# A four-layer graph and expert network: routed blocks of 256 and 128 slots in alternation, and a reciprocal in six pieces

## The chip, the cores and the metric

The kernel runs on one core of one Trainium2 chip. The metric is the device time of one execution in microseconds (us). Three runs of the kernel before gave 1815.20, 1812.18 and 1809.31 us, a median of 1812.18. The profile is of a further execution that took 1809.96 us; its span from first to last instruction is 1807.9 us.

## The reference, cut to what matters

`x` holds 1354 rows of 256 numbers. Four layers follow one another; each is a graph step (a product with the 1354 x 1354 matrix `adj` or something derived from it) and a feed-forward step. Three of the feed-forward steps (`f0`, `f1` and `f3` in the kernel) route every row to the best two of eight experts. What is left out below does not touch the change.

```python
x = x + L0_gnn(layernorm(x), adj)
x = x + L0_ffn(layernorm(x))       # f0: 8 experts, hidden width 512
x = x + L1_gnn(layernorm(x), adj)  # divides by sqrt of a count per column of adj
x = x + L1_ffn(layernorm(x))       # f1: 8 experts, hidden 1024, and two shared ones
x = x + L2_gnn(layernorm(x), adj)
x = x + L2_ffn(layernorm(x))       # a state-space scan and two dense experts
x = x + L3_gnn(layernorm(x), adj, adj)
x = x + L3_ffn(layernorm(x))       # f3: 8 experts, hidden 1024

# one routed step (f1; f0 and f3 differ in the gates and in which gelu):
probs = softmax(t @ gate_w.T + gate_b)
top_v, top_i = top_k(probs, 2)
cw = zeros_like(probs).at[arange(T)[:, None], top_i].add(top_v)
hr = gelu(einsum('td,efd->etf', t, rw1) + rb1[:, None, :])
oe = einsum('etf,edf->etd', hr, rw2) + rb2[:, None, :]
routed = einsum('etd,te->td', oe, cw)

# L1_gnn, the part whose column counts the change touches:
head = (adj > 0) / maximum(sqrt(sum(head * head, axis=-1, keepdims=True)), EPS)
inc = adj + head
out = (inc @ cur) / sum(inc, axis=-1, keepdims=True)
```

## The kernel before, in words

Rows lie in 11 tiles of 128 (`NT`). In a routed step every row has two places, 2816 in all (`SLOTS` = 22 tiles). The rows of one expert are collected into blocks of 256 slots (`BLK`), two halves of 128 (`HALVES`). Every expert's last block is filled up, so 18 blocks (`NB`) hold any routing, 36 halves (`NHB`). Which expert a block belongs to is computed on the chip (`ek`), and so are the row numbers that it gathers (`gi`) and scatters to (`zi`).

The routing is a row of small VectorE instructions: `route_a` (gates, the rank of each expert, L1409 to L1429), `route_b` (running counts from a matmul, first slot of each expert, slot of each row, one-hot matrices; L1436 to L1473), a product on TensorE (L702) that turns "row to slot" into "slot to row", and `route_c` (L1478 to L1485). Nearly each instruction waits for the one before. In f0 and f3 nothing else is at hand then; in f1 the routing stands between parts of the dense shared expert `da`.

A block k then goes through the engines like this. SyncE (SP) loads the expert's weights in pieces of 512 KB, four a block in f1 and f3 (pieces 0 and 1 for the first layer, 2 and 3 for the second) and two in f0. Each goes into one of four staging buffers and is issued once VectorE has split the piece that lay there before (L462). A piece is split into a high f16 part, by ScalarE (L1043; for piece 3 by GpSimd, POOL, L590), and a low one, by VectorE (L1380). Ahead of the first piece of a block SP issues two loads of biases (L453, L454), which wait until the outputs of four blocks earlier are out. POOL gathers the block's rows by indirect DMA, one of 128 rows for each half (L571), four blocks ahead, and scatters its outputs, one for each half (L578). TensorE (PE) turns the rows (`turn`, L714), and ScalarE and VectorE split the result (L1067, L1490).

PE's order is written out: turn(k+1), first_layer(k) (L728: for each of 8 hidden tiles, 4 in f0, six f16 matmuls with 256 columns), second_layer(k-1) (L744: per half 24 matmuls, 12 in f0). ScalarE's turn k begins when second_layer(k-2) is done: it makes the high parts of pieces 0 and 1 of block k+1, the split of its rows, the activations of block k (L1102), their high parts (L1080), and the high part of piece 2 of block k. VectorE's turn k makes the low parts of the same things in that order, and between the low parts of pieces 2 and 3 and after them takes the outputs of block k-1 out of PSUM (L1511). Weights and hidden values lie in two slots, by k odd or even.

In f0, VectorE does other work after its turns (`beside_f0`): after turn 3 `head_norms`, a maximum and a reciprocal of the counts for 1354 columns (L1687, L1688), and after turns 12 to 17 the first blocks of the next matrix.

Of the kernel before, what the change touches and what calls it, by code (L numbers as in the profile page):

```python
# [12 lines left out]
P = 128  # L13
N = 1354
# [23 lines left out]
def rows(t):  # L38
# [7 lines left out]

BLK = 256
HALVES = BLK // P
TOKENS = NT * P
SLOTS = 2 * NT  # L50
NB = (2 * TOKENS + 8 * (BLK - 1)) // BLK
NHB = NB * HALVES
PER_E = -(-TOKENS // BLK)
# [7 lines left out]
    ("f0", NB * 2, NB * HALVES),  # L61
# [3 lines left out]
    ("f1", NB * 4, NB * HALVES),  # L65
# [9 lines left out]
    ("f3", NB * 4, NB * HALVES),  # L75
# [86 lines left out]
def build(nc, a, out):  # L162
    ctx = ExitStack()
    with ctx:
# [18 lines left out]
        zd = {k: nc.dram_tensor(f"zd_{k}", (SLOTS * P + NHB * P, D), F32, kind="Internal").ap() for k in ROUTED}  # L183
# [26 lines left out]
        gi = sbi("gi", [P, NHB])  # L210
        zi = sbi("zi", [P, NHB])
# [43 lines left out]
        def row_buffers(ap, n):  # L255
# [4 lines left out]
                   "f1": row_buffers(work[:, 4096:5120], 4) + row_buffers(V, 4),  # L260
# [19 lines left out]
        iota_hb = dsp[:, 128:128 + NHB]  # L280
        spill = dsp[:, 164:164 + NHB]
        pid1 = dsp[:, 200:201]
        c_no = dsp[:, 201:201 + SLOTS]
        k_no = dsp[:, 223:223 + NB]
        thr = dsp[:, 241:241 + PER_E]
        reset = dsp[:, 247:247 + 8 * NT]
        quad_bias = dsp[:, 335:335 + len(QUADS)]
# [3 lines left out]
        A16 = xT[:, 1408:1408 + SLOTS * NHB // 2].bitcast(F16).rearrange("p (c h) -> p c h", c=SLOTS)  # L291
        AB16 = xT[:, 1804:1804 + SLOTS * NHB].bitcast(F16).rearrange("p (c h) -> p c h", c=SLOTS)
# [150 lines left out]
        def _(sp):  # L443
# [45 lines left out]
            def load_rows(stage_):  # L489

                sp.wait_ge(h_split, PAIR0[stage_] + NB * FB[stage_] // 2)
                for n in range(YB):
                    sp.wait_ge(z_out[n], DMA * (HALVES * (BLOCK0[stage_] + NB) // YB))
# [1573 lines left out]
```

## Time and profile before

| | |
|---|---|
| Median of three runs | 1812.18 us |
| Profiled execution, its time / its span | 1809.96 / 1807.9 us |
| PE busy | 1448.8 us (80%) |
| VectorE (DVE) busy | 1313.9 us (73%) |
| ScalarE (ACT) busy | 796.7 us (44%) |
| GpSimd (POOL) busy | 626.5 us (35%) |
| Bytes moved by DMA | 174.05 MB |
| f0, block loop | from about 184 to 322 us |
| f1, block loop | from about 488 to 693 us |
| f3, block loop | from about 1577 to 1781 us |

The shares of busy time are means over stages with different limits, so each stage has to be read by itself. In the profile's slices TensorE's clock is near full in all three block loops and low in the routing ahead of f0 and f3. In the rows below, a line starts with the start and the length in us, then come engine, line of the kernel, operation, tile written and tiles read, shape and count; in brackets stands how long the engine had been idle before and what ended that.

### The profile page before, as it was taken

To read this page: it belongs to the slowest core of one execution; us is meant where nothing else is said; L and a number is where in the kernel's file an instruction comes from. 1 tells how busy PE (TensorE), PEld (TensorE's weight loads), DVE (VectorE), ACT (ScalarE), POOL (GpSimd) and SP (SyncE) were. 2 spreads that over 40 slices of the span, in tenths; PEclk is the share of its full clock that TensorE was granted. 3 is DMA by queue.
4 is the path that set the end of the run, shared out by engine and by line. 5 is a ranking of instruction groups with operands and counts; after the bars stand their busy time and mean duration, and the time that the engine had idled before them with its cause. 6 is when DMAs were issued, how large, how long until landed. Compare 5 with 4: busy or idle time off the path is not lost.

```text
span 1807.9 us, 22612 instructions
## 1 busy us (share of the span) xinstructions
PE 1448.8 (80%) x8406; PEld 1055.8 (58%) x8406; DVE 1313.9 (73%) x1881; ACT 796.7 (44%) x1355; POOL 626.5 (35%) x390
## 2 busy tenths in 40 slices
PE   2692688398899999889956878788797998399993
PEld 2582576285778885667422333233566777388883
DVE  6656678867478885676669999999554647578884
ACT  1001667005377776231485545545252112188771
POOL 8003564100267762000004656656000000247762
PEclk7595899698999999999967989999899999599997
DMA  5003576302367773001000000000220000368873
GB/s 219 1 24 91 169 219 205 108 24 62 97 216 261 251 240 125 29 25 39 0 0 0 0 1 0 1 1 0 108 86 18 1 0 23 123 202 260 258 247 118
DMA packets 72729, 174.05 MB, mean 96 GB/s; under 512 B 16898, under 2 KB 38524, under 8 KB 72108
## 3 DMA queue, kind: packets, MB, share of 16 engines
q1 hardware_dynamic: 60716, 132.24, 22.8%
q0 software_dynamic: 11904, 40.37, 6.4%
q8 instruction: 66, 1.08, 0.2%
q14 instruction: 43, 0.35, 0.1%
HBM read 152.71 MB, written 19.87 MB: 95 GB/s over the span
## 4 chain that ended last, share of the span: by engine, by line
PE 50%; DVE 29%; issue 7%; ACT 6%; DMA 5%; POOL 1%; SPq 0%; ACTq 0%; DVEq 0%; POOLq 0%
PE psY L822 13%; DVE work L1839 10%; PE psY L744 10%; PE psH L728 10%; PE psH L771 4%; PE psY L786 3%; PE psY L834 3%; DMA wparts<-in_w 2%; DVE work L1834 2%; DVE x L1540 2%; DVE xn L1350 1%; PE psH L899 1%; PE psM L683 1%; ACT xn L1102 1%; PE psH L908 1%
## 5 line engine op out<-in xcount | busy, mean ns | idle before, releaser
L636 POOL TENSOR_TENSOR work<-work,wparts 128x904 f32<-128x904 f32 x96 | 201.6, 2101 | 237.5 <-DVE work L1839 232.9
L728 PE MATMUL psH<-V,wparts 128*128 128x256 f16 x2160 | 251.7, 276 | 20.1 <-DVE wparts L1380 12.1
L744 PE MATMUL psY<-wparts,work 128*128 128x256 f16 x2160 | 246.3, 274 | 18.9 <-DVE wparts L1380 18.5
L728 PEld LDWEIGHTS psH<-V,wparts 128*128 128x128 f16 x2160 | 211.0, 98 | 53.7 <-DVE wparts L1380 13.9
L744 PEld LDWEIGHTS psY<-wparts,work 128*128 128x128 f16 x2160 | 210.8, 98 | 48.4 <-DVE wparts L1380 23.3
L956 PE MATMUL psH<-work,ident 128*128 128x452 f32 x384 | 176.1, 587 | 45.7 <-POOL work L636 31.6
L1839 DVE TENSOR_TENSOR_SCAN work<-psM,carry,work 128x452 f32<-128x452 f32 x192 | 206.3, 1134 | 0.0
L1262 ACT ACTIVATE psM<-adjT,mA 128x452 f32<-128x452 f32 x192 | 123.1, 642 | 152.9 <-DVE work L1839 152.9
L1500 DVE SCALAR_TENSOR_TENSOR work<-xn,work 128x512 f16<-128x512 f32 x180 | 131.6, 759 | 67.5 <-ACT work L1080 67.2
L571 POOL DMA_INDIRECT V<-xd_f,gi x40 | 51.8, 1295 | 340.3 <-DVEq L1485 329.2
L956 PEld LDWEIGHTS psH<-work,ident 128*128 128x128 f32 x384 | 68.7, 197 | 150.1 <-issue 71.5
L1102 ACT ACTIVATE xn<-psH,b 128x256 f32<-128x256 f32 x360 | 146.5, 484 | 17.1 <-PE psH L728 16.5
L1380 DVE SCALAR_TENSOR_TENSOR wparts<-stage,wparts 128x1024 f16<-128x1024 f32 x102 | 123.9, 1220 | 24.0 <-ACT wparts L1043 18.2
L590 POOL TENSOR_SCALAR wparts<-stage 128x1024 f16<-128x1024 f32 x34 | 101.2, 2976 | 93.2 <-DMA stage<-in_w 85.8
L822 PE MATMUL psY<-xn,work 128*128 128x257 f32 (+3 forms) x484 | 108.4, 387 | 30.3 <-DVE xn L1350 28.8
L822 PE MATMUL psY<-V,adjT 128*128 128x256 f32 (+6 forms) x484 | 112.3, 396 | 12.0 <-DVE xT L1927 6.9
L822 PEld LDWEIGHTS psY<-xn,work 128*128 128x128 f32 (+3 forms) x484 | 91.5, 190 | 47.0 <-issue 29.1
L822 PEld LDWEIGHTS psY<-V,adjT 128*128 128x128 f32 (+3 forms) x484 | 94.0, 195 | 29.9 <-DVE xT L1927 7.7
L1080 ACT ACTIVATE work<-xn 128x512 f16<-128x512 f32 x180 | 110.0, 651 | 0.0
L786 PE MATMUL psY<-wparts,work 128*128 128x256 f16 (+1 forms) x792 | 92.4, 278 | 16.0 <-DVE x L1583 16.0
L1043 ACT ACTIVATE wparts<-stage 128x1024 f16<-128x1024 f32 x68 | 72.0, 1068 | 70.1 <-DMA stage<-in_w 59.8
L1012 ACT ACTIVATE std<-var 128x8 f32<-128x8 f32 (+1 forms) x20 | 4.3, 214 | 219.5 <-DVE var L1340 219.5
(283 smaller groups left out, 2440.6 us busy)
## 6 DMA issues: line engine op xcount, KB each, us to landing
stage<-in_w SPq DMA_DIRECT2D x102, 512.0 KB, 5.1
xT<-in_w SPq DMA_DIRECT2D x36, 512.0 KB, 6.8
adjT<-in_w SPq DMA_DIRECT2D x36, 512.0 KB, 6.5
wparts<-in_w SPq DMA_DIRECT2D x18, 512.0 KB, 6.3
adjT<-in_adj SPq DMA_DIRECT2D x11, 677.0 KB, 17.1
adjT<-in_adj POOLq DMA_DIRECT2D x1, 7447.0 KB, 22.1
tmp<-in_b SPq DMA_DIRECT2D x30, 128.0 KB
b<-in_b SPq DMA_DIRECT2D x28, 128.0 KB, 5.0
```

Source lines behind the costliest of these rows:

```text
L636: nc.gpsimd.tensor_tensor(hC[k % 2][:, b, :], hS[k % 2][:, b, :], Cs[k % 4].rearrange("p (o n) -> p o n", o=1).broadcast_to([P, 2, MW]), A ...
L728: last = nc.tensor.matmul(psH[i % H_BANKS][:, f % 2 * BLK:(f % 2 + 1) * BLK], wp[fb][:, ws, 0, wq, (kk * fb + f) * P:(kk * fb + f + 1) * P ...
L744: last = nc.tensor.matmul(psY[y % Y_BANKS][:, 0:D], hB[fb][s][hq][:, f, h * P:(h + 1) * P], wp[fb][:, ws, 1, wq, f * D:(f + 1) * D], start ...
L786: last = nc.tensor.matmul(psY[(y0 + i) % Y_BANKS][0:rows(t), 0:D], hT[fb][(s * NC + c + half) % 2][hq][:, f, n_ * P:n_ * P + rows(t)], wp[ ...
L822: last = nc.tensor.matmul(psY[y % Y_BANKS][0:rows(t), 0:cols], src(j)[0:rows(j), t * P - off:t * P - off + rows(t)], values[0:rows(j), j, ...
L956: last = nc.tensor.matmul(psH[d][:, 0:MW], ident[:, :], hC[k % 2][:, d, :], start=(n == 0), stop=(n == DS - 1))
L1080: nc.scalar.activation(hB[fb][k % 2][0][:, 2 * p:2 * p + 2, :], hraw[:, g % 4, :].rearrange("p (f n) -> p f n", f=2), ACT.Copy, scale=HS). ...
L1102: last = nc.scalar.activation(hraw[:, g % 4, f % 2 * BLK:(f % 2 + 1) * BLK], psH[i % H_BANKS][:, f % 2 * BLK:(f % 2 + 1) * BLK], func, bia ...
L1262: nc.scalar.activation(psA[s % 2][:, 0:MW], delta[:, d, c * MW:(c + 1) * MW], ACT.Exp, scale=mA3[:, n, d:d + 1])\
L1380: stt(lo, staged(stage_, STAGED[q][0]), WS, hi, ALU.mult, ALU.subtract).then_inc(w_split, 1)
L1500: stt(lo, hraw[:, g % 4, :].rearrange("p (f n) -> p f n", f=2), HS, hi, ALU.mult, ALU.subtract).then_inc(h_split, 1)
L1839: nc.vector.tensor_tensor_scan(hS[k % 2][:, d, :], psA[s % 2][:, 0:MW], dBx[k % 2][:, d, :], carry[:, n * DB + d:n * DB + d + 1], ALU.mult ...
```

## The change

Experts are now filled up to a multiple of 128 slots. 29 units of 128 (`NU`) hold any routing. They are done in 18 blocks as before, 11 of which are pairs of units (256 slots) and 7 single units (128 slots). The order is fixed, P for pair and S for single: P P S P S P P S P S P P S P S P P S. Each expert gets a number of pairs, and one single unit where its count of units is odd; single units are numbered from the end of the unit numbers (NU - 1) downward, and so a pair that no expert needs takes the last expert's weights. `UNIT[k]` lists the units of block k, `UW[k]` counts them, `U0[k]` counts the units ahead of block k. Every wait that counted halves now counts units.

The core of the diff (all other edits put `UW`, `U0`, `UNIT` or `NU` in the place of `HALVES` and `NHB`):

```diff
+NU = (2 * TOKENS + 8 * (P - 1)) // P
+PB = 11
+for _c in "PPSPSPPSPSPPSPSPPS":
+    if _c == "P":
+        _b = next(_pairs)
+        UNIT.append((2 * _b, 2 * _b + 1))
+    else:
+        UNIT.append((next(_odd),))
...
-                   "f1": row_buffers(work[:, 4096:5120], 4) + row_buffers(V, 4),
+                   "f1": [xT[:, 2560:2816]] + row_buffers(work[:, 4096:4864], 3) + row_buffers(V, 4),
...
                 gather(stage_, 0)
                 gather(stage_, 1)
+                gather(stage_, 2)
                 if stage_ == "f1":
                     pool.wait_ge(y_done, Y0["da"] + NT + 1)
-                gather(stage_, 2)
                 gather(stage_, 3)
...
                     for f in (2 * p, 2 * p + 1):
                         for kk in range(KD):
                             for wq, xq in parts:
-                                last = nc.tensor.matmul(psH[i % H_BANKS][:, f % 2 * BLK:(f % 2 + 1) * BLK],
+                                last = nc.tensor.matmul(psH[i % H_BANKS][:, f % 2 * w:(f % 2 + 1) * w],
                                                         wp[fb][:, ws, 0, wq, (kk * fb + f) * P:(kk * fb + f + 1) * P],
-                                                        xb[s][xq][:, kk * BLK:(kk + 1) * BLK],
+                                                        xb[s][xq][:, kk * w:(kk + 1) * w],
...
-                for h in range(HALVES):
-                    y = Y0[stage] + k * HALVES + h
+                for h in range(UW[k]):
+                    y = Y0[stage] + U0[k] + h
...
-                own(nc.vector.tensor_reduce(r_nb, used, AX_X, ALU.add))
...
-                own(tt(r_pos, r_start, psM[1][:, 0:88], ALU.add))
+                nc.vector.tensor_reduce(r_u, used, AX_X, ALU.add)
+                own(nc.vector.tensor_reduce(pairs_, used[:, :, 1:PER_E:2], AX_X, ALU.add))
+                own(stt(odd, pairs_, -2.0, r_u, ALU.mult, ALU.add))
...
+                own(tt(r_rank, r_excl, psM[1][:, 0:88], ALU.add))
+                stt(r_d8, r_pre[:, 8:16], -float(P), r_t8, ALU.mult, ALU.add)
+                own(stt(et(r_ge), e88(pairs_), float(BLK), et(r_rank), ALU.mult, ALU.is_le))
+                stt(et(r_pos), e88(r_pre[:, 0:8]), float(BLK), et(r_rank), ALU.mult, ALU.add)
+                own(tt(et(r_ge), et(r_ge), e88(r_d8), ALU.mult))
+                own(tt(r_pos, r_pos, r_ge, ALU.add))
...
-            def head_norms():
+            def head_norms(i):
+                n = nB[:, i * N // 6:(i + 1) * N // 6]
...
             def beside_f0(k):
-                if k == 3:
-                    head_norms()
+                if 3 <= k < 9:
+                    head_norms(k - 3)
```

How the order changes on PE, at the second to fourth block of f1. `psM` rows are `turn`, `psH` rows first_layer, `psY` rows second_layer. Before:

```order
L714 MATMUL psM<-ident,work 128x128 x4
L728 MATMUL psH<-V,wparts 128x256 x48
L744 MATMUL psY<-wparts,work 128x256 x48
L714 MATMUL psM<-ident,work 128x128 x4
L728 MATMUL psH<-V,wparts 128x256 x48
```

Now, the same place:

```order
L740 MATMUL psM<-ident,work 128x128 x4
L754 MATMUL psH<-V,wparts 128x128 x48
L770 MATMUL psY<-wparts,work 128x256 x48
L740 MATMUL psM<-ident,V 128x128 x2
L754 MATMUL psH<-V,wparts 128x256 x48
L770 MATMUL psY<-wparts,work 128x256 x24
```

A single block keeps its 48 first-layer matmuls, with half the columns, and has 24 matmuls in its second layer and 2 transposes. No two singles stand next to each other.

On POOL at the start of f1 (the `xd_f,gi` rows are gathers, the L590 row is the high part of piece 3 of block 0). Before:

```order
L571 DMA V<-xd_f,gi 128x256 [waits xd_out,idx_set]
L571 DMA V<-xd_f,gi 128x256 x3
L571 DMA work<-xd_f,gi 128x256 [waits y_done]
L571 DMA work<-xd_f,gi 128x256 x3
L590 ISA
L590 TENSOR_SCALAR wparts<-stage 128x1024 [waits st_in1]
```

Now:

```order
L595 DMA V<-xd_f,gi 128x256 [waits xd_out,idx_set]
L595 DMA V<-xd_f,gi 128x256 x3
L595 DMA xT<-xd_f,gi 128x256
L595 DMA work<-xd_f,gi 128x256 [waits y_done]
L595 DMA work<-xd_f,gi 128x256
L614 ISA
L614 TENSOR_SCALAR wparts<-stage 128x1024 [waits st_in1]
```

Two gathers instead of four stand between the wait for the end of `da` and the weights.

On VectorE in f0, the end of turn 3 (`V<-V` are the column counts). Before:

```order
L1380 SCALAR_TENSOR_TENSOR wparts<-stage,wparts 128x1024
L1511 SCALAR_TENSOR_TENSOR work<-psY,b 128x256 x2
L1687 TENSOR_SCALAR V<-V 128x1354
L1688 RECIPROCAL V<-V 128x1354
L1380 SCALAR_TENSOR_TENSOR wparts<-stage,wparts 128x1024
```

Now, up to the second piece:

```order
L1408 SCALAR_TENSOR_TENSOR wparts<-stage,wparts 128x1024
L1553 SCALAR_TENSOR_TENSOR work<-psY,b 128x256
L1731 TENSOR_SCALAR V<-V 128x225
L1732 RECIPROCAL V<-V 128x225
L1408 SCALAR_TENSOR_TENSOR wparts<-stage,wparts 128x1024
L1532 SCALAR_TENSOR_TENSOR V<-psM,V 128x512
L1542 SCALAR_TENSOR_TENSOR work<-xn,work 128x2x128 x2
L1408 SCALAR_TENSOR_TENSOR wparts<-wparts 128x1024
L1553 SCALAR_TENSOR_TENSOR work<-psY,b 128x256
L1553 SCALAR_TENSOR_TENSOR wparts<-psY,b 128x256
L1731 TENSOR_SCALAR V<-V 128x226
L1732 RECIPROCAL V<-V 128x226
```

The reciprocal of 1354 columns is now six of 225 or 226, after turns 3 to 8.

## Rows read from the trace of the kernel before

**Rows 1.** Windows: busy us of PE, PEld, DVE, ACT, POOL; clock; DMA share; GB/s.
```profile
500.00:690.00 190.00, 185.05 (x1677) 164.16 (x1676) 153.17 (x187) 144.82 (x272) 132.97 (x80) 0.99 0.74 237
1585.00:1780.00 195.00, 191.58 (x1735) 169.83 (x1734) 154.93 (x192) 150.39 (x284) 124.92 (x78) 0.99 0.70 225
```

**Rows 2.** Timeline of PE in f1, one block.
```profile
578.69 5.42 PE L728 MATMUL psH<-V,wparts 128*128 128x256 f16 x48
583.95 5.40 PE L744 MATMUL psY<-wparts,work 128*128 128x256 f16 x48
589.18 0.60 PE L714 MATMUL psM<-ident,work 128*128 128x128 f32 x4
589.62 5.42 PE L728 MATMUL psH<-V,wparts 128*128 128x256 f16 x48
```

**Rows 3.** Waits in f1, 550 to 680 us: total, times, longest.
```profile
ACT wparts L1043 <- PE psY L744: 25.9, 11, 2.4
```

**Rows 4.** Chain of waits in f0, parts of one round.
```profile
251.34 5.76 DMA wparts<-in_w
258.75 1.46 ACT xn L1102 x4
263.37 0.76 DVE work L1511 x2
265.31 7.20 DMA wparts<-in_w
```

**Rows 5.** Line L702 in f1: ns min/median/max, first and last start.
```profile
L702 PE MATMUL psM<-xT x22: 196/198/198, 461.9 to 462.6; 128*128 128x72 f16 x22
```

**Rows 6.** Timeline of DVE at the start of f3, low part of piece 3.
```profile
1603.01 1.21 DVE L1380 SCALAR_TENSOR_TENSOR wparts<-stage,wparts 128x1024 f16<-128x1024 f32 x1
1623.43 1.21 DVE L1380 SCALAR_TENSOR_TENSOR wparts<-stage,wparts 128x1024 f16<-128x1024 f32 x1
```

**Rows 7.** Timeline of SP (DMA issues) at the start of f3.
```profile
1606.41 0.91 SPq L463 DMA_DIRECT2D adjT<-in_w  x2
```

**Rows 8.** Timeline of ACT at the start of f3.
```profile
1613.22 1.06 ACT L1043 ACTIVATE wparts<-adjT 128x1024 f16<-128x1024 f32 x1 [1.41 <-DMA adjT<-in_w]
1615.88 1.56 ACT L1102 ACTIVATE xn<-psH,b 128x256 f32<-128x256 f32 x4
1619.77 1.20 ACT L1080 ACTIVATE work<-xn 128x512 f16<-128x512 f32 x2
1620.81 1.10 ACT L1043 ACTIVATE wparts<-stage 128x1024 f16<-128x1024 f32 x1
1623.21 1.06 ACT L1043 ACTIVATE wparts<-adjT 128x1024 f16<-128x1024 f32 x1 [1.30 <-DMA adjT<-in_w]
```

**Rows 9.** Timeline of PE in f0: first layers of blocks 4, 7 and 17.
```profile
211.25 2.79 PE L728 MATMUL psH<-V,wparts 128*128 128x256 f16 x24
239.25 2.79 PE L728 MATMUL psH<-V,wparts 128*128 128x256 f16 x24
311.51 2.79 PE L728 MATMUL psH<-V,wparts 128*128 128x256 f16 x24 [0.68 <-DVE wparts L1380]
```

**Rows 10.** Timeline of DVE in f0.
```profile
215.94 8.62 DVE L1688 RECIPROCAL V<-V 128x1354 f32<-128x1354 f32 x1
252.09 1.23 DVE L1380 SCALAR_TENSOR_TENSOR wparts<-stage,wparts 128x1024 f16<-128x1024 f32 x1 [1.95 <-ACT wparts L1043]
```

**Rows 11.** Timeline of PE and DVE in `da` and at the start of f1.
```profile
438.36 0.25 DVE L1451 TENSOR_TENSOR V<-V,psM 128x88 f32<-128x88 f32 x1
440.44 0.98 DVE L1461 TENSOR_TENSOR xT<-dsp,V 128x792 f16<-128x792 f32 x1
455.34 1.89 PE L786 MATMUL psY<-wparts,work 128*128 128x256 f16 x8 [6.48 <-DVE x L1583]
505.76 1.62 PE L744 MATMUL psY<-wparts,work 128*128 128x256 f16 x7 [4.49 <-DVE wparts L1380]
```

**Rows 12.** Timeline of POOL at the start of f1.
```profile
492.44 0.95 POOL L571 DMA_INDIRECT work<-xd_f,gi  x1 [0.30 <-issue]
500.70 3.74 POOL L590 TENSOR_SCALAR wparts<-stage 128x1024 f16<-128x1024 f32 x1 [7.32 <-issue]
```

More of the change, by code:

```diff
@@ L47 @@
 BLK = 256
-HALVES = BLK // P
 TOKENS = NT * P
 SLOTS = 2 * NT
-NB = (2 * TOKENS + 8 * (BLK - 1)) // BLK
-NHB = NB * HALVES
-PER_E = -(-TOKENS // BLK)
+NU = (2 * TOKENS + 8 * (P - 1)) // P
+PB = 11
+assert NU - 2 * PB == 7 and (NU - 8) // 2 < PB and 2 * PB * P <= 2 * TOKENS
+PER_E = -(-TOKENS // P)
+_pairs, _odd = iter(range(PB)), iter(range(2 * PB, NU))
+UNIT = []
+for _c in "PPSPSPPSPSPPSPSPPS":
[4 more added lines that the diff above has]
+        UNIT.append((next(_odd),))
+NB = len(UNIT)
+UW = [len(_b) for _b in UNIT]
+U0 = [sum(UW[:_k]) for _k in range(NB + 1)]
+assert sorted(sum(UNIT, ())) == list(range(NU))
 ROUTED = {"f0": 4, "f1": 8, "f3": 8}
@@ L129 @@
 XG, YB = 4, 4
+GATHERED = [sum(UW[_m % NB] for _m in range(_n % XG, _n + 1, XG)) for _n in range(3 * NB)]
 B_LOAD = {}
@@ L492, in load_rows @@
                 for n in range(YB):
-                    sp.wait_ge(z_out[n], DMA * (HALVES * (BLOCK0[stage_] + NB) // YB))
+                    sp.wait_ge(z_out[n], DMA * len(range(n, UNIT0[stage_] + NU, YB)))
                 for g in (0, 1):
@@ L608, in blocks @@
                     if k >= 2:
-                        for h in range(HALVES):
+                        for h in range(UW[k - 2]):
                             scatter(stage_, k - 2, h)
@@ L614, in blocks @@
                 for k in (NB - 2, NB - 1):
-                    for h in range(HALVES):
+                    for h in range(UW[k]):
                         scatter(stage_, k, h)
@@ L736, in second_layer @@
                 pe.wait_ge(w_split, Q[stage, k, PIECES[stage] - 1] + 1)
[L737 to L738 removed]
+                for h in range(UW[k]):
+                    y = Y0[stage] + U0[k] + h
                     pe.wait_ge(y_used, y + 1)
@@ new lines, in route_b @@
+                nc.vector.tensor_reduce(r_u, used, AX_X, ALU.add)
+                own(nc.vector.tensor_reduce(pairs_, used[:, :, 1:PER_E:2], AX_X, ALU.add))
+                own(stt(odd, pairs_, -2.0, r_u, ALU.mult, ALU.add))
+                ahead = r_64.rearrange("p (s e f) -> p s e f", s=2, e=8)
+                two = (lambda v: v.rearrange("p (s e) -> p s e", s=2))
+                own(tt(ahead, before[:, :].rearrange("p (e f) -> p e f", e=8).unsqueeze(1).broadcast_to([P, 2, 8, 8]),
+                       two(r_ps).unsqueeze(2).broadcast_to([P, 2, 8, 8]), ALU.mult))
@@ new lines, in route_b @@
+                own(nc.vector.tensor_reduce(two(r_pre), ahead, AX_X, ALU.add))
+                own(tt(r_end, r_pre, r_ps, ALU.add))
+                past = r_ek.rearrange("p (s k e) -> p s k e", s=2, e=8)
+                own(tt(past, k_no.unsqueeze(3).broadcast_to([P, 2, NB, 8]), two(r_end).unsqueeze(2).broadcast_to([P, 2, NB, 8]),
+                       ALU.is_ge))
+                own(nc.vector.tensor_reduce(r_ekf.rearrange("p (s k) -> p s k", s=2), past, AX_X, ALU.add))
+                stt(ek[:, :], r_ekf[:, 0:NB], 7.0, r_ekf[:, NB:2 * NB], ALU.min, ALU.min).then_inc(ek_set, 1)
@@ L1521, in blocks @@
                         weights_lo(stage_, k, i)
-                        if k and half > 1:
+                        if k and half > 1 and i - half < UW[k - 1]:
                             output(k - 1, i - half)
                     if k and half == 1:
-                        for h in range(HALVES):
+                        for h in range(UW[k - 1]):
                             output(k - 1, h)
@@ L1528, in blocks @@
                         beside(k)
-                for h in range(HALVES):
+                for h in range(UW[NB - 1]):
                     output(NB - 1, h)
```

148 lines of the change are left out of this document (75 added, 73 removed).

## The prediction

> **What bounds the kernel now.** I read the windows of the block loops first. In f1 and f3 PE is busy 185 of 190 and 192 of 195 us at a granted clock of 0.99, while DVE, ACT and POOL have 19 to 36% to spare and DMA is busy 70 to 74% of the time [rows 1]. The timeline shows PE without a gap: 5.26 us of first layer, 5.23 of second layer, 0.44 of transposes, so a block every 10.93 us [rows 2]. ACT begins each turn only when PE has finished a second layer, and loses 25.9 / 11 = 2.4 us a block to that [rows 3]. So f1 and f3 are bound by PE columns, with the weights about 2.4 us ahead. f0 is different: its chain of waits goes through weight transfers, ACT and VectorE's outputs, not through PE [rows 4].
>
> **What the change takes from PE in f1 and f3.** A single block has half the second layer (5.23 / 2 = 2.61 us less) and half the transposes (0.22 less). Its first layer keeps 48 matmuls, each with 128 columns in place of 256. No row shows f16 matmuls of 128 columns at full clock. From below: half of 5.26 / 48 = 109.6 ns is 55; from above: no gain, 109.6. The nearest row is line L702, 72 columns with a 128x128 weight load each, 22 of which start within 0.7 us, 33 ns apart [rows 5]. A straight line between 33 ns at 72 and 109.6 at 256 columns gives 57 ns at 128, which I take: 48 x 57 = 2.7 us, 2.54 less. A single block then costs PE 10.93 - 2.61 - 0.22 - 2.54 = 5.56 us, and the mean over 11 pairs and 7 singles is (11 x 10.93 + 7 x 5.56) / 18 = 8.84 us. PE alone gives 7 x 5.37 = 37.6 us a stage.
>
> The Trainium skill speaks against this: TensorE: Matmul & The Clock Gate, section Back-to-back issue gap, says that in a real stream of weight loads and matmuls one of 128 columns takes about 81 ns, not the 56 of an isolated one. The 33 ns at 72 columns [rows 5], with a weight load for each, are hard to bring together with such a floor. By 81 ns a single block would cost 6.7 us and the mean of PE would be 9.3, still under the pace found next, so that the sum would stay.
>
> **What takes part of it back.** Each block still needs four weight pieces of 512 KB, single or not. How fast the weight path runs when PE doesn't hold it can be read at the start of f3, where ACT waits for DMA, not for PE. One round there takes two blocks. The low part of piece 3 ends at 1603.01 + 1.21 = 1604.22 [rows 6]. SP then does the biases and issues first-layer pieces at 1606.41, 2.2 us later [rows 7]. ACT starts on them at 1613.22, 6.8 us later, and goes on to the high part of piece 2, which ends at 1621.91, 8.7 us later [rows 8]. Piece 3's low part of that turn ends at 1623.43 + 1.21 = 1624.64, 2.7 us later [rows 6]. That is 20.4 us, 10.2 a block; ACT's two starts that DMA ended, at 1613.22 and 1623.21, are 10.0 apart [rows 8].
>
> In a round whose block is single, eight activations and four high parts shrink. ACT's pitch is 0.60 us at 512 columns (1.20 for two) and 1.06 to 1.10 at 1024, so about 0.9 ns a column: 8 x 128 and 4 x 256 columns are 1.84 us. A single block behind it takes 0.23 off the row split, one ahead of it some 0.3 off the outputs that SP's biases wait for. With 7 of 18 blocks single the mean round is 20.4 - 2.4 x 7/18 = 19.5 us, **9.75 us a block**. Transfer times I leave as in that stretch: a single block moves fewer rows, but weights come closer together. This pace lies between PE's 8.84 (weights never late) and, if transfers take 1.5 us longer in each round, 10.5.
>
> So over the 17 blocks behind the first, the weights take back 17 x (9.75 - 8.84) = 15.5 us. In f1 the present lead of 2.4 us is used up first: 37.6 - 15.5 + 2.4 = 24.5 us gained. f3 starts without a lead: 22.1. What is late next is the high and low parts of the weights; PE will wait ahead of L754 and L770. The pairs next to each other (10.93 us on PE) don't wait, they only recover lateness. DVE's total falls too, and POOL's gathers and scatters go from 36 to 29 each.
>
> **f0.** First layers of blocks 7 and 17 are 72.26 us apart, 7.23 a block; blocks 4 and 7 are 28.0 apart where three blocks should take 21.7 [rows 9]. The difference of 6.3 us is what the reciprocal of 8.62 us costs behind turn 3 [rows 10]. In six pieces with its maximum each is about 1.6 us, beside idle time of VectorE ahead of the next turn of 1.95 us where the row stands. I cost the pieces at nothing; what hides them is that wait for ACT. Where it is shorter they could cost up to 3 us together. The piece of 6.3 goes.
> The round of f0 takes 13.97 us for two blocks, from one weight transfer to the second next [rows 4]. With a single block its activations (pitch 0.39, four of them in 1.46) shrink by 4 x 128 columns and the last high part by 256, 0.7 us; the next row split by 0.23; an output of 0.38 falls away. 8 rounds x 7/18 x 1.3 = 4.0 us gained. PE's shorter blocks are worth nothing there, since PE waits already.
>
> **Start of f1.** PE waits 4.49 us for the weights of block 0's second layer [rows 11], which POOL makes 7.32 us after its last gather for a reason that the profile doesn't show [rows 12]. Two of the four gathers in front go; each takes 0.95 + 0.30. If POOL's delay follows the gathers, that is 2.5 us earlier, if it has a cause of its own, 0. I take 2.5, since the instruction follows the gather in program order.
>
> **Routing.** `route_b` has 7 more small instructions; an 88-wide one takes 0.25 us, and the one-hot instruction of 0.98 us loses 7 of 36 columns, 0.19, and two after it shrink alike [rows 11]. Four of the new ones are not waited for. Between 0 and 7 x 0.25 = 1.75, I take 1.0 us. It is on the path in all three stages: in f1 too, as PE waits 6.48 us in `da` for outputs that VectorE does after the routing [rows 11]. Three times 1.0 is 3.0 us lost.
>
> **Sum.** -24.5 - 22.1 - 6.3 - 4.0 - 2.5 + 3.0 = -56.4 us. From the profiled execution's 1809.96 that is 1753.6. It lies 2.2 us below the median of the runs, so I expect **1755 us** as a median, 57 below 1812.18.
>
> **Rivals.**
> *PE keeps its pace.* Weights run ahead while two pairs follow each other, and nothing is late: 2 x 37.6 = 75.2 in place of 46.6, 1727 us. For it: PE has gaps nowhere in f1 now, and the present lead of 2.4 us a block. Against it: the free pace of 10.2 us at the start of f3 is slower than 8.84, and only 0.45 us a block of that goes with the singles. By the rule of 81 ns this rival would come to about 1743.
>
> *Transfers stretch.* Weights, gathers and scatters come closer and take 1.5 us longer: pace 10.5, 17 x 1.66 = 28.2 given back in each stage, 11.8 and 9.4 gained, sum -31, 1781 us. For it: DMA is busy 74% at 10.93 us a block [rows 1], and all of it grows denser. In the Trainium skill, DMA: Bandwidth & Descriptors, section Issuing engines are not separate DMA queues, transfers of SP and POOL run on the same 16 engines and interleave; no row here tells whose transfer held up whose. Against it: the free stretch of f3 was as dense, and singles move 0.26 MB less.
>
> *A matmul of 128 columns costs as much as one of 256.* Then a single block takes PE 8.1 us, the mean is 9.83, just over the pace of the weights: 7 x 2.83 = 19.8 us a stage, sum -49, 1763 us. Against it: the 33 ns at 72 columns [rows 5].
>
> *Slower: the first-layer pieces land too late.* The place is the transfer between SP's issue and ACT's high part, 6.8 us now. Each 2 us more make a block 1 us longer. At 10.1 us the round is 22.8, 11.4 a block, and all gains are gone; at 11 us the blocks take 11.85, and the kernel 1827 us. For it: only that four pieces must pass per block, whatever its size. Against it: bytes fall, and PE's present pace would be missed with half the columns gone in seven blocks.
>
> **How the numbers follow.** The forecast has 0.62 (its own range 1745 to 1766, from pace 9.5 to 10.0 and the small terms), PE's pace 0.13, stretched transfers 0.15, costly matmuls 0.07, slower or nothing 0.03. The range of 1732 to 1780 leaves out the fastest part of the first rival and the last one. Differences under 0.3% (5.4 us) can't be told from none in this kernel. Faster by more: 0.95; within: 0.03; slower: 0.02.
>
> **What would show it.** Right: in f1 and f3 single and pair first layers of about 2.7 and 5.3 us, PE waiting for wparts ahead of them for about 0.9 us a block, ACT's wait for PE nearly gone and its wait for DMA in its place, about 18 x 9.75 = 175 us for the 18 blocks of a stage in place of 197; in f0 no gap after block 4. Wrong: PE busy without gaps (the first rival), landing times well over 6.8 us (the second), first layers of single blocks at 4 us or more (the third). The forecast fails if the weight path at the start of f3 isn't the same path that binds later.

## The result, and the profile after

The changed kernel took 1766.36 us (median of four runs, 1765.95 to 1769.64) against 1811.64 for the kernel before on the same chip: a ratio of 0.9755, 95% interval 0.9738 to 0.9772. That is 45 us faster, where 57 was forecast; the time lies inside the range, 11 us above the predicted value and at the upper edge of the band of 1745 to 1766 that the forecast kept for itself. The profiled execution took 1766.2 us, its span is 1764.4.

The windows of the three block loops, from block 2 to block 16 in f1 and f3 (start and end; length; busy us and instructions of PE, PEld, DVE, ACT, POOL; clock; DMA share; GB/s):

```profile
182.80:310.60 127.80, 93.50 (x834) 77.40 (x834) 97.54 (x140) 82.33 (x162) 58.07 (x50) 0.94 0.62 194
502.30:642.80 140.50, 126.19 (x1247) 111.58 (x1246) 116.29 (x147) 106.86 (x224) 92.47 (x57) 0.96 0.82 263
1573.00:1715.00 142.00, 125.73 (x1247) 111.32 (x1245) 116.80 (x149) 105.58 (x221) 95.46 (x57) 0.98 0.81 261
```

PE, gapless before [rows 2], is now idle for a tenth of f1 and f3, and no engine is busy all the time. 140.5 / 14 is 10.03 us a block in f1, 142.0 / 14 is 10.14 in f3, in place of 10.93. Who waits now, in f1 from 502 to 643 us (total, times, longest):

```profile
POOL wparts L614 <- DMA stage<-in_w: 40.3, 14, 6.2
ACT wparts L1069 <- DMA xT<-in_w: 36.0, 25, 3.5
PE psY L770 <- DVE wparts L1408: 14.0, 6, 3.9
```

ACT's wait for PE [rows 3] has gone; a wait for weight transfers stands in its place, and PE waits behind it, 14.0 us in the 14 blocks. PE's timeline in f1 answers to [rows 2]:

```profile
502.34 2.86 PE L754 MATMUL psH<-V,wparts 128*128 128x128 f16 x48
505.04 5.40 PE L770 MATMUL psY<-wparts,work 128*128 128x256 f16 x48
510.49 5.42 PE L754 MATMUL psH<-V,wparts 128*128 128x256 f16 x48
515.75 2.78 PE L770 MATMUL psY<-wparts,work 128*128 128x256 f16 x24
518.80 2.86 PE L754 MATMUL psH<-V,wparts 128*128 128x128 f16 x48
524.94 7.08 PE L770 MATMUL psY<-wparts,work 128*128 128x256 f16 x48 [3.27 <-DVE wparts L1408]
```

A single block's first layer takes 505.04 - 502.34 = 2.70 us, its second 2.78. At 524.94 PE has waited 3.3 us for the low part of a weight piece; the layer then runs in 7.08 us in place of 5.40.

### The profile page after: what moved, and what is told of

The parts are those of the page before. It is cut to its first block, busy times and chain, and to the rows that moved or that the text cites. A ratio compares the mean times of both kernels' runs of the same rounds, so it can differ in the third digit from the quotient of the medians.

```text
span 1764.4 us, 21640 instructions
## 1 busy us (share of the span) xinstructions
PE 1363.0 (77%) x7944; PEld 978.7 (55%) x7944; DVE 1293.2 (73%) x1891; ACT 760.8 (43%) x1355; POOL 579.7 (33%) x348
## 4 chain that ended last, share of the span: by engine, by line
PE 34%; DVE 33%; DMA 11%; issue 9%; ACT 9%; POOL 2%; SPq 1%; DVEq 0%; ACTq 0%; POOLq 0%
PE psY L848 13%; DVE work L1883 11%; PE psY L812 4%; PE psH L797 4%; DMA stage<-in_w 4%; PE psY L860 3%; DMA xT<-in_w 3%; PE psY L770 3%; ACT xn L1130 2%; DVE wparts L1408 2%; PE psH L754 2%; DVE work L1878 2%; DMA adjT<-in_w 2%; DVE x L1582 2%; DVE xn L1378 1%
## 5 line engine op out<-in xcount | busy, mean ns | idle before, releaser
L770 PE MATMUL psY<-wparts,work 128*128 128x256 f16 x1740 | 211.3, 283 | 51.0 <-DVE wparts L1408 48.8
L754 PE MATMUL psH<-V,wparts 128*128 128x256 f16 (+1 forms) x2160 | 207.3, 255 | 25.4 <-DVE wparts L1408 16.0
L770 PEld LDWEIGHTS psY<-wparts,work 128*128 128x128 f16 x1740 | 174.0, 101 | 83.0 <-DVE wparts L1408 57.4
L754 PEld LDWEIGHTS psH<-V,wparts 128*128 128x128 f16 x2160 | 178.7, 98 | 49.5 <-DVE wparts L1408 18.9
L595 POOL DMA_INDIRECT V<-xd_f,gi x32 | 40.9, 1277 | 339.3 <-DVEq L1527 330.7
L1542 DVE SCALAR_TENSOR_TENSOR work<-xn,work 128x512 f16<-128x512 f32 (+1 forms) x180 | 115.3, 671 | 45.6 <-ACT work L1106 45.4
L1408 DVE SCALAR_TENSOR_TENSOR wparts<-stage,wparts 128x1024 f16<-128x1024 f32 x102 | 127.7, 1257 | 24.4 <-ACT wparts L1069 18.1
L1130 ACT ACTIVATE xn<-psH,b 128x256 f32<-128x256 f32 (+1 forms) x360 | 133.0, 456 | 1.7 <-PE psH L754 1.6
L1106 ACT ACTIVATE work<-xn 128x512 f16<-128x512 f32 (+1 forms) x180 | 97.7, 590 | 0.0
```

Source lines behind the costliest of these rows:

```text
L754: last = nc.tensor.matmul(psH[i % H_BANKS][:, f % 2 * w:(f % 2 + 1) * w], wp[fb][:, ws, 0, wq, (kk * fb + f) * P:(kk * fb + f + 1) * P], x ...
L770: last = nc.tensor.matmul(psY[y % Y_BANKS][:, 0:D], hB[fb][s][hq][:, f, h * P:(h + 1) * P], wp[fb][:, ws, 1, wq, f * D:(f + 1) * D], start ...
L1130: last = nc.scalar.activation(hraw[:, g % 4, f % 2 * w:(f % 2 + 1) * w], psH[i % H_BANKS][:, f % 2 * w:(f % 2 + 1) * w], func, bias=b1[:, ...
L1408: stt(lo, staged(stage_, STAGED[q][0]), WS, hi, ALU.mult, ALU.subtract).then_inc(w_split, 1)
L1542: stt(lo, hraw[:, g % 4, 0:2 * UW[k] * P].rearrange("p (f n) -> p f n", f=2), HS, hi, ALU.mult, ALU.subtract).then_inc(h_split, 1)
```

## The experiments

The question was why a block takes 10.03 to 10.14 us where the prediction had 9.75. The theories, as the expectations name them: **A** (later **R**): a first-layer piece is loaded again only when its one staging buffer has been split, and that round of landing, splitting and issuing sets the pace. **B** (later **T**): the 16 DMA engines, busy 0.8 of their time, are the bound. **C**: PE's columns and its low clock after waits. The kernel before, measured anew beside each batch of runs, had medians of 1808.88 to 1811.64 us, so a difference of 3 us between two experiments tells little. The round that A speaks of, in f1 of the changed kernel; first SP's issues, then ACT's high part of the piece, then VectorE's low part:

```profile
567.44 0.93 SPq L487 DMA_DIRECT2D xT<-in_w  x2
574.41 1.06 ACT L1069 ACTIVATE wparts<-xT 128x1024 f16<-128x1024 f32 x1 [2.02 <-DMA xT<-in_w]
575.50 1.22 DVE L1408 SCALAR_TENSOR_TENSOR wparts<-xT,wparts 128x1024 f16<-128x1024 f32 x1 [0.39 <-ACT wparts L1069]
576.24 0.33 SPq L477 DMA_DIRECT2D b<-in_b  x1
576.75 0.35 SPq L478 DMA_DIRECT2D b<-in_b  x1
577.29 1.70 SPq L487 DMA_DIRECT2D xT<-in_w  x2
```

567.44 to 577.29 is 9.85 us: 7.0 to ACT's start, 1.1, 1.2, and 0.6 until SP, which issues two bias loads ahead of the piece, gets to it. SP's own waits in the window of f3 (total, times, longest) are all for a split:

```profile
SPq L487 <- DVE wparts L1408: 87.8, 35, 5.9
```

**1. Biases behind the pieces.**

```diff
-                    if i == 0:
-                        chosen.append(sp.value_load(ek[0:1, k:k + 1], min_val=0, max_val=7))
-                        if k >= B_SLOTS:
-                            sp.wait_ge(y_used, Y_BANKS + Y0[stage_] + U0[k - B_SLOTS + 1])
...
-                        load_biases(stage_, k, chosen[k])
...
                     load_piece(stage_, k, chosen[k], i)
+                    if i == PIECES[stage_] // 2 - 1:
+                        if k >= B_SLOTS:
+                            sp.wait_ge(y_used, Y_BANKS + Y0[stage_] + U0[k - B_SLOTS + 1])
...
+                        load_biases(stage_, k, chosen[k])
+                        if k + 1 < NB:
+                            chosen.append(sp.value_load(ek[0:1, k + 1:k + 2], min_val=0, max_val=7))
```

> The changed kernel with SP's two bias loads and its read of the next block's expert moved behind the first-layer pieces. Theory A (the pace of 10.0 to 10.1 us a block is the round of a first-layer staging buffer: landing 7, high part 1.1, low part 1.2, SP's issue): SP's issue now follows the end of the low part by 0.55 to 0.75 us with the biases between; without them about 0.2, so 0.35 to 0.55 less per block in f1 and f3, 34 x 0.45 = 15 us, about 1751 us. Theory B (the 16 DMA engines, busy 0.82, are the bound; an earlier issue lands no earlier): within 4 us of 1766. Theory C (PE's columns and its low clock after waits set the pace): within 4 us of 1766.

Measured: 1744.78 us, 0.964 of before (0.9621 to 0.9659), 21.6 below the changed kernel. The size looks like A's and a half, but the place is another. f1, f3 and f0 in that run:

```profile
485.80:623.30 137.50, 126.06 (x1247) 112.02 (x1245) 111.91 (x146) 106.71 (x223) 94.85 (x56) 0.96 0.81 265
1555.90:1694.60 138.70, 125.17 (x1247) 111.28 (x1245) 114.43 (x149) 106.90 (x224) 97.12 (x57) 0.98 0.82 267
182.00:293.10 111.10, 91.94 (x834) 77.40 (x834) 95.75 (x140) 83.57 (x162) 59.62 (x51) 0.94 0.70 226
```

9.82 and 9.91 us a block in f1 and f3 are 0.2 less each, 6 us over these windows together. Runs of the same code differ by as much: f1 with this edit took 9.59 and 9.62 in experiments 3 and 9, f1 without it 10.07, 10.23 and 10.28 in 7, 8 and 11. Over all of these the edit is worth some 0.5 us a block in f1, as A has it, and 0.2 in f3. f0 fell by far more, from 127.8 to 111.1. What SP waited for in f0 of the changed kernel says why:

```profile
SPq L477 <- DVE work L1553: 29.7, 6, 6.9
SPq L477 <- DVE wparts L1553: 29.1, 8, 5.2
SPq L487 <- DVE wparts L1408: 18.6, 3, 10.4
```

58.8 of 77.4 us are not waits for a staging buffer but for an output of four blocks before, which frees the slot of the biases. The weights of the next block stood behind that wait in SP's queue.

**2. The same edit in the kernel before.** Same diff, in its code.

> The kernel before with the biases and the read of the expert behind the first-layer pieces. If the bias edit acts through SP's wait for outputs in f0 and the weight path, and not through the singles: f0 loses 10 to 16 us (SP waits 65 us for outputs there), f1 nothing (PE has no gap), f3 0 to 3: about 1797 us. If it works only together with the blocks of 128: within 4 us of 1809.

Measured: 1792.77 us, 0.9907 (0.9886 to 0.9929). Its f0 and f1:

```profile
182.10:305.70 123.60, 108.79 (x932) 93.57 (x932) 103.47 (x137) 91.82 (x162) 80.85 (x66) 0.93 0.69 219
496.60:660.10 163.50, 163.50 (x1498) 146.26 (x1496) 135.54 (x166) 127.59 (x240) 118.07 (x72) 1.00 0.77 251
```

f0 takes 123.6 us; before it is 137.0, from 184.7 to 321.7. f1 keeps 163.5 / 15 = 10.9 a block, PE without a gap, and f3 keeps its 203 us. So SP's wait held f0 before the change too, and an earlier issue is worth nothing where PE binds.

**3. In f0 one place later still.** As experiment 1, and f0's biases of block k+1 stand behind the second-layer piece of block k.

```diff
+                    u = k + (stage_ == "f0" and k + i > 0)
-                    if i == PIECES[stage_] // 2 - 1:
+                    if i == PIECES[stage_] - 1 if u > k else i == PIECES[stage_] // 2 - 1:
...
-                        load_biases(stage_, k, chosen[k])
+                            load_biases(stage_, u, chosen[u])
```

> As the run with the biases behind the first-layer pieces, and in f0 a block's biases are loaded one place later still: behind the second-layer piece of the block before. In that run f0 fell from 127.8 to 112.4 us, since SP's wait for an output of four blocks before (it frees the bias slot) no longer stands ahead of a first-layer piece; it still stands ahead of a second-layer piece, 39.5 us in all in f0. Theory: SP's wait for outputs still holds transfers in f0; one block later the output is long there: 4 to 10 us less, about 1738 us. Rival: f0 is now set by the chain of ACT and VectorE (6.2 us a block): within 3 us of 1745. f1 and f3 are as in that run.

Measured: 1741.01 us, 0.9625 (0.9602 to 0.9648). SP's waits for outputs in f0 shrink to nothing:

```profile
SPq L487 <- DVE wparts L1412: 58.6, 26, 10.1
SPq L477 <- DVE wparts L1557: 2.4, 6, 0.8
SPq L477 <- DVE work L1557: 0.9, 3, 0.3
```

f0 takes 108.7 us, 2.4 less than in experiment 1 (the 112.4 of the expectation counts a stretch behind the last layer), which is what the rival allowed and less than the theory did: with its waits for outputs nearly gone, SP waits for staging buffers. That f0 is then set by the chain through its splits fits this, but no run tests it.

**4. Half of each first-layer piece.** This kernel leaves out half of the columns of pieces 0 and 1 in f1 and f3.

```diff
+                n_ = PIECE // 2 if stage_ in ("f1", "f3") and i < 2 and u > 1 else PIECE
-                sp.dma_start(staged(stage_, b), w[:, o_:o_ + PIECE]).then_inc(st_in[b], DMA)
+                sp.dma_start(staged(stage_, b)[:, 0:n_], w[:, o_:o_ + n_]).then_inc(st_in[b], DMA)
```

> The changed kernel, but in f1 and f3 each first-layer piece behind block 1 loads only half of its columns (256 KB in place of 512; the other half of the buffer keeps old values). Everything else is issued as before. Theory A: landing falls from 7 us by the transfer of 512 KB at about 260 GB/s, 2 us; the round falls to 8 us, PE becomes the bound at about 8.9 us a block: 34 x 1.15 = 39 us less, about 1727 us. Theory B: a quarter of the bytes goes, pace 10.1 x 0.77 = 7.8, below PE: the same 1727. Theory C: within 5 us of 1766. It prices the transfers, it does not part A from B.

Measured: 1748.76 us, 0.9668 (0.9651 to 0.9685); 130.5 / 14 = 9.32 us a block in f1, 131.8 / 14 = 9.41 in f3. Theory C falls. A and B forecast 39 us, more than twice the 17.6 that came. The transfers did shorten, in f1 of the changed kernel and of this one (count, size, us to landing):

```profile
xT<-in_w SPq DMA_DIRECT2D x28, 512.0 KB, 7.3
```

```profile
xT<-in_w SPq DMA_DIRECT2D x28, 256.0 KB, 4.9
```

2.4 us less of landing, yet 0.7 us less a block. That fits if only the single blocks gain: these 14 turns are 8 pairs and 6 singles, and with the pairs at PE's 10.93 the singles took (140.4 - 87.4) / 6 = 8.8 us and now take 7.2.

**5. The singles together at the end.**

```diff
-for _c in "PPSPSPPSPSPPSPSPPS":
+for _c in "PPSPPPPPPPPPSSSSSS":
```

> The changed kernel with the order PPSPPPPPPPPPSSSSSS: the singles stand together at the end. Theories A and B: where pairs follow each other PE binds at 10.9 us a block, in the run of singles the weights bind. If singles there take 9.0 us (20.4 - 2.4 = 18.0 a round), f1 and f3 take 11 x 10.93 + 7 x 9.0 = 183 each, about 1 to 3 us more than the 181 to 182 now: about 1770 us. If singles take 10.0 us like the mean now (the transfers alone bind), 190 each: about 1783 us. Theory C (PE): singles at 5.6 to 6.5 us each, 160 to 166 per stage, about 1730 us.

Measured: 1768.08 us, 0.9774 (0.975 to 0.9798), the lower of the two values that A and B allowed; C falls again. PE in f1, two first layers in the run of pairs, then the first and last single of the other run:

```profile
537.96 5.42 PE L754 MATMUL psH<-V,wparts 128*128 128x256 f16 x48
581.68 5.42 PE L754 MATMUL psH<-V,wparts 128*128 128x256 f16 x48
603.11 2.86 PE L754 MATMUL psH<-V,wparts 128*128 128x128 f16 x48
645.12 2.85 PE L754 MATMUL psH<-V,wparts 128*128 128x128 f16 x48
```

Pairs: 43.72 / 4 = 10.93, PE's own pace. Singles: 42.01 / 5 = 8.40 (in f3 8.91), weights' pace; PE needs 5.56. Weighted for the 14 turns these give 9.85 and 10.06 us a block, against 10.03 and 10.14 in the changed kernel. So the alternation hardly averages anything: on the whole a pair costs what PE needs and a single what the weights need, in either order.

**6. Every single's first layer twice.**

```diff
-                        for kk in range(KD):
+                        for kk in list(range(KD)) * (2 if UW[k] == 1 and stage != "f0" else 1):
```

The second pass begins the sum anew, so the output stays what it is, not doubled as the expectation has it.

> The changed kernel, but in f1 and f3 every matmul of a single block's first layer is issued twice into the same sum, so that such a first layer takes PE 5.4 us in place of 2.7, as a pair's does (that layer's result of these blocks is doubled). Theories A and B: PE waits 14 us for weights in f1 anyway, and 7 x 2.7 = 19 us more PE work per stage takes that cover up: mean of PE (11 x 10.93 + 7 x 8.3) / 18 = 9.9 against a pace of 10.05: 0 to +8 us in all. Theory C: 2 x 19 = +38 us, about 1804.

Measured: 1779.53 us, 0.9824 (0.9796 to 0.9852). f1 and f3:

```profile
500.60:640.40 139.80, 137.26 (x1534) 125.75 (x1532) 113.62 (x144) 104.82 (x218) 92.83 (x56) 1.00 0.82 259
1580.50:1724.50 144.00, 138.06 (x1535) 125.67 (x1534) 113.38 (x145) 103.58 (x217) 94.89 (x56) 1.00 0.78 254
```

9.99 us a block in f1 (10.03 without the extra work) and 10.29 in f3 (10.14), though PE issues 288 more matmuls in each window. The clock is 1.00 throughout, so the low clock behind PE's waits isn't what sets the pace either. Behind block 16, where no more weights are to come for the stage, the extra matmuls do show: the loops' ends take 4.7 us more in f1 and 3.3 in f3. As wholes f1's loop takes 4.1 us more and f3's 6.3. The total is 13 us up, over the 0 to 8 that A and B allowed and far under C's 38; f0 was 3.9 us shorter in this profile, and the rest lies in stages that the two kernels share.

**7. Piece 3's high part on ACT.** The trace offered one more candidate: piece 3's buffer makes a round of its own through POOL.

```diff
-        _by = "pool" if _s in ROUTED and _n == 4 and _i == _n - 1 else "act"
+        _by = "act"
...
```

In the rest of the edit POOL's step for piece 3 goes, and ACT's turn takes it in behind piece 2.

> The changed kernel with the high part of weight piece 3 made by ACT (1.1 us) in place of POOL (2.8 us), biases as they were. Theory P (the round of piece 3's buffer, landing 4.8, POOL 2.8, low part 1.2, SP's issue, is what a single block waits for: PE's 14 us of waits in f1 stand ahead of second layers): its round falls by 1.7 us, singles' turns by 1 to 1.7, f1 and f3 by 7 to 12 us each: about 1748 us. Theory X (the round of the first-layer pieces binds): ACT has 1.1 us more between two turns of first-layer pieces, nothing else moves: 0 to +15 us, 1766 to 1780.

Measured: 1763.82, 1768.04 and 1775.61 us in three executions, on record as 0.9786 (0.9752 to 0.982); a fourth took 2660 us, for which no trace speaks. 10.07 us a block in f1, 9.96 in f3, where theory P wanted 0.4 to 0.7 us a block less in both. It falls: POOL's 2.8 us are hidden.

**8. Eight staging buffers in f3.** In f3 the tile of the adjacency matrix is free; six pieces can stage there, eight in all.

```diff
-BUFFERS = {"f0": 4, "da": 2, "f1": 4, "dz": 2, "f2": 2, "f3": 4}
+BUFFERS = {"f0": 4, "da": 2, "f1": 4, "dz": 2, "f2": 2, "f3": 8}
...
-                      "f3": adjT[:, 0:2 * PIECE]}
+                      "f3": adjT[:, 0:6 * PIECE]}
```

> The changed kernel with eight staging buffers in f3 in place of four (the six wide ones in the tile of the adjacency matrix, which is free there); f1 and f0 stay as they are and serve as controls. Theory R (each first-layer piece is loaded again only when its one buffer has been split; a round of landing 7, high 1.1, low 1.2 and SP's issue leaves no lead for the singles, whose turn it holds at 8.4 to 9.1 us): with a second buffer per piece the weights run ahead during the pairs, f3 goes from 10.14 to about 9.0 us a block, 14 to 20 us less, about 1749 us. Theory T (the 16 DMA engines, at 0.8 of their time, are the bound): more transfers in flight land later each, pace within 0.2 us of 10.1, about 1765 us.

Measured: 1756.44 us, 0.9709 (0.969 to 0.9728). f1, the control, and f3:

```profile
503.00:646.20 143.20, 127.75 (x1246) 112.59 (x1244) 114.67 (x146) 107.55 (x224) 95.80 (x57) 0.95 0.79 259
1577.50:1705.40 127.90, 122.91 (x1246) 110.46 (x1244) 115.18 (x147) 105.09 (x222) 88.85 (x54) 0.99 0.82 274
```

f3 goes from 10.14 to 9.14 us a block, f1 stays (10.23). More pieces are in flight, and they do land later, as theory T says (medians of the two tiles 7.0 and 9.2 us, in the changed kernel 7.1 and 4.2), but more bytes pass, 274 GB/s after 261, and the block takes 1.0 us less: it was not the engines' bandwidth that held the singles but how early a piece could be issued. Theory R holds, T falls. SP's waits in f3's window say the same: of the 87.8 us for splits 2.0 are left, and what it waits for now are the outputs that free the bias slots.

```profile
SPq L477 <- DVE work L1553: 72.9, 14, 8.6
SPq L487 <- DVE wparts L1408: 2.0, 9, 0.3
```

The second buffer is there for all four pieces, so this run alone doesn't tell the first-layer pieces' round from the other two's; experiment 4, which touched only the first-layer pieces, and 7 point to the first. f3's loop as a whole is 173.0 us in place of 188.3, 15 less; the total shows 10, mostly since f1's loop was 4 us slower in this run (189.0 for 184.9).

**9. All that helped together.** Experiments 3 and 8 in one kernel.

> All that helped together: the biases and the read of the expert behind the first-layer pieces (in f0 one place later still), and eight staging buffers in f3. The biases alone gave 1741 us. By theory R f3 gives 12 to 18 us on top, about 1726 us; by theory T nothing, about 1741 us.

Measured: 1724.96 us (1721.0 to 1730.89), 0.9531 (0.9508 to 0.9553), the best version, 41 us below the changed kernel. Its f0, f1 and f3:

```profile
184.90:291.60 106.70, 87.30 (x834) 74.82 (x834) 95.62 (x140) 83.28 (x162) 60.30 (x50) 0.99 0.72 235
484.90:619.60 134.70, 123.61 (x1247) 110.44 (x1246) 111.25 (x145) 106.00 (x222) 92.79 (x56) 0.99 0.83 269
1553.20:1677.30 124.10, 121.34 (x1247) 109.74 (x1245) 116.71 (x149) 106.34 (x224) 91.03 (x56) 1.00 0.86 292
```

f3 runs at 8.86 us a block with PE busy 121.3 of 124.1 us: here PE nearly keeps its pace, which for these 8 pairs and 6 singles is (8 x 10.93 + 6 x 5.56) / 14 = 8.63. DMA reaches 0.86 and 292 GB/s, more than in the windows above; so 0.82 was no ceiling.

**10. The six pieces alone, in the kernel before.** Only `head_norms` and its call as in the change.

> The kernel before with only the count reciprocals in six pieces behind turns 3 to 8 of f0. If the prediction's step is right, the gap of 6.3 us ahead of block 7 goes and nothing else moves: about 1803 us. If the pieces cost VectorE what the lump did, or lateness in f0 is set elsewhere: within 2 us of 1809.

Measured: 1803.43 us, 0.996 (0.9945 to 0.9974), 6.9 us less. First layers of blocks 4, 7 and 17 in f0, which answer to [rows 9]:

```profile
209.30 2.79 PE L728 MATMUL psH<-V,wparts 128*128 128x256 f16 x24 [0.20 <-issue]
230.61 2.79 PE L728 MATMUL psH<-V,wparts 128*128 128x256 f16 x24 [0.76 <-DVE wparts L1380]
304.57 2.79 PE L728 MATMUL psH<-V,wparts 128*128 128x256 f16 x24 [1.45 <-DVE wparts L1380]
```

Blocks 4 to 7 take 21.3 us in place of 28.0: the gap is gone, as predicted. But blocks 7 to 17 take 74.0 in place of 72.3 and the first four blocks 2.4 more, so that in this profile the loop as a whole is only 2.0 us shorter (135.0 for 137.0). Of the 9 us between the two profiled executions 4.3 lie ahead of f0's first layer, where the two kernels are the same. So the total near the forecast 1803 is in part luck: that the gap goes is shown, that it is worth 6.3 us is not.

**11. f1's gather of block 2 back in its old place.**

```diff
                 gather(stage_, 1)
-                gather(stage_, 2)
                 if stage_ == "f1":
                     pool.wait_ge(y_done, Y0["da"] + NT + 1)
+                gather(stage_, 2)
                 gather(stage_, 3)
```

> The changed kernel with f1's gather of block 2 back behind the wait for the dense layer da, as before (it was put ahead of it). The prediction had 2.5 us for it: POOL's high part of block 0's last piece follows the gathers in program order, each 0.95 + 0.30 us; the changed kernel has two gather instructions fewer there (block 2 is single: one; block 3 is a pair: two). If that is right, first layer of block 0 to its second layer goes from 15.65 us back by one gather, 1.25 us, to about 16.9, and the time by as much, about 1767.5 us. If POOL's delay has a cause of its own, the 15.65 us stay.

Measured: 1772.57 us, 0.9786 (0.9758 to 0.9815). POOL's last gather and its high part for block 0, in the changed kernel, then in this one:

```profile
481.12 1.08 POOL L595 DMA_INDIRECT work<-xd_f,gi  x1 [0.30 <-issue]
490.71 3.06 POOL L614 TENSOR_SCALAR wparts<-stage 128x1024 f16<-128x1024 f32 x1 [8.50 <-issue]
```

```profile
483.70 0.95 POOL L595 DMA_INDIRECT work<-xd_f,gi  x1 [0.30 <-issue]
493.31 3.65 POOL L614 TENSOR_SCALAR wparts<-stage 128x1024 f16<-128x1024 f32 x1 [8.66 <-issue]
```

POOL's delay follows its last gather, 8.5 and 8.7 us behind it, whenever that is (7.3 in [rows 12]). From first to second layer of block 0 it is 17.7 us again (15.65 in the changed kernel, 17.6 before): 2.0 more where one gather was to give 1.25. The gather makes 1.26 of it, as forecast, and the high part, 3.65 us long in place of 3.06, most of the rest. The total is 6 us up, of which this term explains 2.

## Why the prediction was right, and where it missed

**PE's columns: right.** A first layer of 128 columns was put at 57 ns a matmul (the straight line through the two rows gives 56); 2.70 us / 48 is 56.3, and in experiment 6 the second 48 cost (5.55 - 2.86) / 48 = 56. The rival of costly matmuls is out, and that the measured 1766 lies near its 1763 is chance. The Trainium skill (TensorE: Matmul & The Clock Gate, section Back-to-back issue gap) gives about 81 ns a matmul for a stream of weight loads and matmuls of 128 columns; each of these matmuls has its weight load, and the trace disagrees.

**What binds next: right in kind.** PE waits for weights, if ahead of second layers only, ACT for DMA and no longer for PE. The rival in which PE keeps its pace didn't come true here, but nearly did in f3 of experiment 9 once loads could be issued earlier. Stretched transfers are a part at most: from before to after the median landing of first-layer pieces goes from 6.8 to 7.2 us in f1 and from 6.6 to 6.9 in f3, that of second-layer pieces from 5.0 to 3.9 and from 4.8 to 4.1, where that rival needed 1.5 us a round. By the prediction's sum 0.4 us of landing is 0.2 us a block; but the singles of experiment 5 kept inside the unstretched pace, as the next part shows, so the miss doesn't need it.

**The pace of the weights: mis-sized.** The step that failed is "the pairs next to each other (10.93 us on PE) don't wait, they only recover lateness", with the mean of 9.75 us a block built on it. It takes the weight path as running on at its own mean, ahead during pairs and behind during singles. With one buffer for each piece it can't run ahead: a buffer is free only when its piece is split, and that is as late as ACT's turn. The row that the prediction had read for it, 20.4 us for two blocks, was right: less 2.4 a single it gives 9.0 us for singles, and experiment 5 measured 8.4 and 8.9. What was wrong was to average it with the pairs in place of taking the larger of the two in each turn: (11 x 10.93 + 7 x 9.0) / 18 = 10.2, where 10.03 and 10.14 were measured. The size: f1's loop, from block 0's second layer to block 17's, gained 187.4 - 169.3 = 18.1 us (24.5 forecast), f3's, from block 0's first layer on, 203.8 - 188.3 = 15.5 (22.1). These 13 us make the miss; what the small terms were off by and 3 us elsewhere nearly cancel. Experiment 8, which gives each piece a second buffer and changes nothing else, gives 15 us of f3 back.

**f0: right sum, wrong reason.** 10.3 us were forecast, 9.2 came (137.0 to 127.8). The gap of 6.3 is gone, but in experiment 10 the loop as a whole shortened by 2.0 only, since what set the pace of the other blocks stayed. How the 9.2 divide between the pieces and the single blocks no run shows. And the round of 13.97 us was read as transfers, activations and splits that single blocks shorten; the chain showed the transfer and not what held its issue. SP's own waits in f0, which the prediction didn't read, show it in the kernel before, 65 us for outputs of four blocks before:

```profile
SPq L453 <- DVE wparts L1511: 35.4, 7, 11.7
SPq L453 <- DVE work L1511: 29.4, 7, 5.0
```

Moving the biases gave 13 us of f0 in the kernel before and 17 to 19 behind the change, more than f0's part of the change itself.

**f1's start: right.** 2.0 us for 2.5 (15.65 after, 17.6 before), by the mechanism that experiment 11 shows: two gathers fewer, and POOL's delay starts earlier.

**Routing: right sign, low.** PE's wait for the slots of the rows, in f0 and f3 (10.34 in both before):

```profile
170.52 1.25 PE L727 MATMUL psM<-xT 128*128 128x58 f16 x22 [11.70 <-DVE xT L1506]
1535.38 1.25 PE L727 MATMUL psM<-xT 128*128 128x58 f16 x22 [11.70 <-DVE xT L1506]
```

That is 1.36 us more in each. From the counts' first matmul to the first layer it is 1.1 us more in f0 and 1.75 in f3 (gathers included), and in `da` PE's wait is 7.84 in place of 6.48 [rows 11]: 4.2 in all where 3.0 stood.

**The sum.** -18.1 - 15.5 - 9.2 - 2.0 + 4.2 = -40.6 us; the two profiled executions are 43.8 apart (1809.96 and 1766.2). The 3 us left lie in stages that the change doesn't touch, mostly ahead of f0's routing; from f1's end to f3's start alone two profiles here, after and experiment 6, differ by 4 us.

## What to carry to other kernels

Work of alternating size averages out only if the buffers between the stages hold a lead; with one buffer for each piece, take the larger of the two times in every turn, not the mean of each path. Read what the DMA-issuing queue itself waits for: a small load with a wait of its own (a bias slot) ahead of a large one hides in the chain of waits as a slow transfer. And an engine that reads 0.82 of its time with waits on every side may still have room: issue earlier before cutting bytes.

## What the runs showed of the hardware that was not expected

- Behind a wait of 3.3 us PE ran at a granted clock of 0.58 from 525 to 529 us (read one microsecond at a time it is 0.50, the lower of its two levels, 1.2 GHz, from 526 to 529), and a second layer took 7.08 us in place of 5.40:

```profile
521.00:524.90 3.90, 0.66 (x12) 0.48 (x9) 3.90 (x6) 1.66 (x2) 3.41 (x3) 1.00 0.69 263
525.00:529.00 4.00, 4.00 (x23) 2.87 (x24) 3.17 (x4) 3.24 (x9) 1.75 (x2) 0.58 0.92 300
```

  Experiment 6 kept the clock at 1.00 and the pace of f1 stayed, so this cost nothing that shows in f1's pace.
- At the start of f1 POOL stood still behind its gathers for 7.3 to 8.7 us in these three kernels, and for up to 9.9 us in the other runs, before its next tensor instruction, with nothing in the profile to wait for. It did not grow with the number of gathers ahead of it: 7.3 behind four, 8.7 behind three, 8.5 behind two. And it isn't a cost of gathers as such: at the start of f3 the same instruction follows the last of seven gathers within 0.1 us (1547.50 + 0.95 to 1548.48 in the changed kernel). In f1 it is POOL's first tensor instruction behind its two PARTITION_ALL_REDUCE of 133 to 149 us in the kernel before; whether that is the cause no run tests. Nor does much more than the 2.0 us hang on it: with the piece on ACT, in experiment 7, block 0's second layer still starts 14.9 us behind its first, for 15.65.
- Eight buffers in place of four raised what DMA moved in f3 from 261 to 274 GB/s, at later landings, and with the biases behind the pieces to 292, where the medians are 6.2 and 5.6 us in place of 7.0 and 9.2.
